# Mamba stage: the B rows of VectorE's drives, from PSUM rows made by one-hot matmuls to the spread SBUF tile

**Profiler page.** How to read it: one execution, slowest core, us unless ns; L and a number is a source line. 1 busy time by engine, 2 the same in 40 slices (tenths; PEclk the granted TensorE clock), 3 DMA queues, 4 the chain that set the end, 5 groups by cost and what they waited for, 6 DMA issues and landing times. The chain is left out here.

```text
span 5455.2 us, 49103 instructions
## 1 busy us (share of the span) xinstructions
PE 4518.1 (83%) x16564; PEld 2926.1 (54%) x16564; DVE 3527.0 (65%) x3752; ACT 2658.4 (49%) x5696; POOL 3045.2 (56%) x1535
## 2 busy tenths in 40 slices
PE   5667988878888888888888888888888888888877
PEld 4555467676775445555454545455545455554543
DVE  3343321222221888888888888888888888888872
ACT  1111122222223666666666656666666666666641
POOL 1000000000000888888888888888888888888870
PEclk7566965755558899989999989999989999989996
DMA  1000000000001222222222222322221212222210
GB/s 53 1 1 20 0 7 1 22 1 16 1 1 38 81 111 76 110 74 97 89 102 84 91 94 75 111 77 109 76 109 74 111 75 111 75 89 96 90 53 13
DMA packets 51734, 342.83 MB, mean 63 GB/s; under 512 B 19911, under 2 KB 29808, under 8 KB 34908
## 3 DMA queue, kind: packets, MB, share of 16 engines
q1 hardware_dynamic: 51484, 339.69, 16.8%
HBM read 336.42 MB, written 3.24 MB: 62 GB/s over the span
## 5 line engine op out<-in xcount | busy, mean ns | idle before, releaser
L1585 POOL TENSOR_TENSOR m_hid<-m_hid,m_bcs 128x864 f32<-128x864 f32 x1024 | 2145.1, 2102 | 518.2 <-DVE m_hid L1579 509.0
L1579 DVE TENSOR_TENSOR_SCAN m_hid<-ps,m_hid 128x864 f32<-128x864 f32 x1024 | 1979.6, 1947 | 111.3 <-ACT ps L1521 86.3
L1521 ACT ACTIVATE ps<-m_dt,m_a_neg 128x280 f32<-128x280 f32 x3072 | 1355.2, 485 | 809.3 <-DVE m_hid L1579 804.6
L1605 PE MATMUL ps<-m_hid,ident 128*128 128x512 f32 (+1 forms) x4096 | 1730.2, 557 | 10.7 <-POOL m_hid L1585 10.7
L1605 PEld LDWEIGHTS ps<-m_hid,ident 128*128 128x128 f32 x4096 | 825.0, 203 | 730.0 <-issue 568.0
L1569 POOL TENSOR_TENSOR m_hid<-m_dtu,m_bcs 128x864 f32<-128x864 f32 x448 | 902.2, 2014 | 193.9 <-DMA m_bcs<-bc_rows 193.9
L1548 PE MATMUL ps<-m_proj,ident 80*128 80x288 f32 x1024 | 417.3, 508 | 359.1 <-issue 303.5
L262 POOL COPY at_xt<-xn 96x216 f32<-96x216 f32 x33 | 12.0, 363 | 1217.0 <-PE ps L316 538.1
L1561 DVE TENSOR_TENSOR m_hid<-m_dtu,ps 128x864 f32<-128x864 f32 x512 | 523.6, 1033 | 121.3 <-PE ps L1548 121.3
L1548 PEld LDWEIGHTS ps<-m_proj,ident 80*128 80x128 f32 x1024 | 218.6, 232 | 544.0 <-issue 494.8
L386 ACT ACTIVATE at_pt<-ps 108x432 f32<-108x432 f32 x132 | 68.8, 530 | 721.9 <-PE ps L331 718.0
(11 more groups left out here) (257 smaller groups left out, 5083.1 us busy)
## 6 DMA issues: line engine op xcount, KB each, us to landing
m_bcs<-bc_rows SPq DMA_DIRECT2D x128, 2304.0 KB, 12.0
m_w_next<-in_m_w_scan SPq DMA_DIRECT2D x16, 313.5 KB, 14.2
m_w_in<-in_m_w_in SPq DMA_DIRECT2D x16, 288.0 KB, 8.2
m_w_gate<-in_m_w_in SPq DMA_DIRECT2D x16, 288.0 KB, 3.4
patches<-in_patches SPq DMA_DIRECT2D x6, 576.0 KB, 6.5
moe_w<-in_moe_w SPq DMA_DIRECT2D x2, 1296.0 KB, 10.9
f_w<-in_f_w SPq DMA_DIRECT2D x4, 576.0 KB, 4.6
bc_rows<-m_proj SPq DMA_DIRECT2D x64, 36.0 KB, 1.5
```

Source lines behind the costliest of these rows:

```text
L1521: last = act.activation(d[:, :, 1:], images(dt[:, q % 2, j, :])[:, :, 1:], ACT.Exp, scale=a_neg[:, j, n:n + 1])
L1579: dve.tensor_tensor_scan(v, wide(DECAY + 2 * (n % 2)), v, 0.0, ALU.mult, ALU.add).then_inc(scanned.sem, 1)
L1585: pool.tensor_tensor(hid[:, n, :, :], hid[:, n, :, :], bc(bcs[:, q % 2, ST + n:ST + n + 1, :], [128, JC, Q4]), ALU.mult).then_inc(read_out ...
L1605: last = pe.matmul(wide(YB)[:, lo:hi], ident[:, :], v[:, lo:hi], start=False, stop=n == ST - 1, skip_group_check=True)
```

**Timings so far.**

- time, median of 3 (lowest to highest): 5456.63 us (5447.79 to 5459.11)
- profiled execution: its own time, its span: 5456.95 us, 5455.2 us
- granted TensorE clock, mean of the span: 0.832
- busy: TensorE (PE): 4518.1 us (83%)
- busy: VectorE (DVE): 3527.0 us (65%)
- busy: GpSimd (POOL): 3045.2 us (56%)
- busy: ScalarE (ACT): 2658.4 us (49%)
- scans (L1579), 1,024: 1979.6 us, 1.947 each
- reads (L1585), 1,024: 2145.1 us, 2.102 each; 518.2 us idle before them
- GpSimd drives (L1569), 448: 902.2 us, 2.014 each
- VectorE drives from PSUM (L1561), 512: 523.6 us, 1.033 each; 121.3 us idle before them
- row matmuls (L1548), 1,024 for 512 rows: 417.3 us; 359.1 us idle before them
- from 3000 to 3500 us: busy DVE, POOL, PE: 423.89, 423.73, 422.99 us

**Task.**

```python
def norm(x, w):
    return x * lax.rsqrt(jnp.mean(x * x, axis=-1, keepdims=True) + 1e-5) * w

def mamba_layer(x, p):                    # x: (32, 36, 192); 384 channels, 16 states, 16 layers
    in_w, cw, cb, xp_w, dtw, dtb, a_log, dp, ow, nw = p
    u, z = jnp.split(norm(x, nw) @ in_w.T, 2, axis=-1)
    u = silu(causal_conv(u, cw, cb))      # 4 taps
    proj = u @ xp_w.T
    dt_r, Bm, Cm = proj[..., :48], proj[..., 48:64], proj[..., 64:]
    dt = softplus(dt_r @ dtw.T + dtb)
    A = -jnp.exp(a_log)
    # for every image, along its 36 tokens, for each of the 16 states n:
    #   h = exp(dt_t * A) * h + (dt_t * u_t) * B_t      <- dt*u*B is the "drive"
    #   y_t = sum over n of h * C_t
    y = selective_scan(u, dt, A, Bm, Cm, dp)            # + u * dp
    return x + (y * silu(z)) @ ow.T
```

**Patch.** The one-hot matmuls are removed together with their waits and their semaphore, and all nine drives of VectorE read their row of B from `bcs`, as one of them and GpSimd's drives did before. The projection to `proj` gets a wait of its own on `added`, which the removed row 6 had stood for.

```diff
--- before.py
+++ after.py
@@ -1244,8 +1244,6 @@
             PR = DR + SP
             JQ = JC * Q4
             DRIVE_DVE = (0, 1, 4, 6, 7, 8, 13, 14, 15)
-            ROW_BANK = {0: 1, 1: 0, 6: 1, 7: 1, 8: 1, 13: 0, 14: 1, 15: 0}
-            ROWS = tuple(ROW_BANK)
             DRIVE_POOL = (2, 3, 5, 9, 10, 11, 12)
             POOL_STEP = {1: 5, 3: 9, 5: 10, 7: 11, 9: 12, 12: 2 + ST, 14: 3 + ST}
             NDD, NDP = len(DRIVE_DVE), len(DRIVE_POOL)
@@ -1286,7 +1284,7 @@
                 z_made, z_ready = S("m_z_made"), S("m_z_ready")
                 proj_made, proj_copied, dt_made, stepped, dtu_made = (S("m_proj_made"), S("m_proj_copied"), S("m_dt_made"),
                                                                       S("m_stepped"), S("m_dtu_made"))
-                bc_out, b_spread, c_spread, b_row = S("m_bc_out"), S("m_b_spread"), S("m_c_spread"), S("m_b_row")
+                bc_out, b_spread, c_spread = S("m_bc_out"), S("m_b_spread"), S("m_c_spread")
                 decayed, driven_dve, driven_pool, scanned, read_out, y_summed = (
                     S("m_decayed"), S("m_driven_dve"), S("m_driven_pool"), S("m_scanned"), S("m_read_out"), S("m_y_summed"))
                 gated, out_made, added = S("m_gated"), S("m_out_made"), S("m_added")
@@ -1424,6 +1422,8 @@
                         pe.wait_ge(w_mid_got.sem, w_mid_got.at(32 * (l + 1)))
                         if after_first(P):
                             pe.wait_ge(normed.sem, normed.at(min(P + 2, QUARTERS) if isinstance(P, int) else P + 2))
+                        if after_first(P - 1):
+                            pe.wait_ge(added.sem, added.at(P - 1))
                         for j in range(JC):
                             last = pe.matmul(ps[:PR, WB, :Q4], w_mid[:, j, 0:PR], u[:, q % 2, j, :],
                                              start=j == 0, stop=j == JC - 1)
@@ -1522,43 +1522,12 @@
                                               scale=a_neg[:, j, n:n + 1])
                     last.then_inc(decayed.sem, 1)
 
-                def spread_row(pe, Q, q, n):
-
-                    pe.wait_ge(proj_copied.sem, proj_copied.at(Q + 1))
-                    if n == 6:
-                        pe.wait_ge(z_ready.sem, z_ready.at(Q + 1))
-                        if after_first(Q):
-                            pe.wait_ge(added.sem, added.at(Q))
-                    if n in (7, 8):
-                        pe.wait_ge(driven_dve.sem, driven_dve.at(NDD * Q + DRIVE_DVE.index(n)))
-                    if n == 13:
-                        pe.wait_ge(conv.sem, conv.at(3 * (min(Q + 3, QUARTERS) if isinstance(Q, int) else Q + 3)))
-                        pe.wait_ge(stepped.sem, stepped.at(min(Q + 2, QUARTERS) if isinstance(Q, int) else Q + 2))
-                        pe.wait_ge(driven_dve.sem, driven_dve.at(NDD * Q + DRIVE_DVE.index(8) + 1))
-                    if n == 15:
-                        pe.wait_ge(driven_dve.sem, driven_dve.at(NDD * Q + DRIVE_DVE.index(13) + 1))
-                    if n == 0:
-                        if after_first(Q):
-                            pe.wait_ge(driven_dve.sem, driven_dve.at(NDD * (Q - 1) + DRIVE_DVE.index(14) + 1))
-                        else:
-                            pe.wait_ge(conv.sem, conv.at(6))
-                    if n == 1 and after_first(Q):
-                        pe.wait_ge(driven_dve.sem, driven_dve.at(NDD * Q))
-                    row = DR + n
-                    pe.matmul(ps[:, WB + ROW_BANK[n], :Q4], bc(ident[:PR, row:row + 1], [PR, 128]), proj[:, q % 2, :],
-                              start=True, stop=True).then_inc(b_row.sem, 1)
-
                 def drive_dve(dve, Q, q, n):
                     dve.wait_ge(dtu_made.sem, dtu_made.at(Q + 1))
                     if after_first(ST * (Q - 1) + n + 1):
                         dve.wait_ge(y_summed.sem, y_summed.at(ST * (Q - 1) + n + 1))
-                    if n in ROWS:
-                        dve.wait_ge(b_row.sem, b_row.at(len(ROWS) * Q + ROWS.index(n) + 1))
-                        row = ps[:, WB + ROW_BANK[n]:WB + ROW_BANK[n] + 1, :Q4]
-                    else:
-                        dve.wait_ge(b_spread.sem, b_spread.at(16 * (Q + 1)))
-                        row = bcs[:, q % 2, n:n + 1, :]
-                    dve.tensor_tensor(hid[:, n, :, :], dtu[:, q % 2, :, :], bc(row, [128, JC, Q4]),
+                    dve.wait_ge(b_spread.sem, b_spread.at(16 * (Q + 1)))
+                    dve.tensor_tensor(hid[:, n, :, :], dtu[:, q % 2, :, :], bc(bcs[:, q % 2, n:n + 1, :], [128, JC, Q4]),
                                       ALU.mult).then_inc(driven_dve.sem, 1)
 
                 def drive_pool(pool, Q, q, n):
@@ -1729,11 +1698,8 @@
                                 sum_y(pe, Q, q, 0)
                                 if norm:
                                     Norm.mean(pe, Q + 2, (q + 2) % 4)
-                                spread_row(pe, Q, q, 6)
                                 sum_y(pe, Q, q, 1)
-                                spread_row(pe, Q, q, 7)
                                 sum_y(pe, Q, q, 2)
-                                spread_row(pe, Q, q, 8)
                                 sum_y(pe, Q, q, 3)
                                 if more:
                                     Prepare.mid_proj(pe, P, p, l if q < 3 else l + 1)
@@ -1746,16 +1712,9 @@
                                     Prepare.u_proj(pe, Q + 2, (q + 2) % 4, l + 1 if q >= 2 else l)
                                 for n in range(7, 10):
                                     sum_y(pe, Q, q, n)
-                                spread_row(pe, Q, q, 13)
-                                spread_row(pe, Q, q, 14)
                                 sum_y(pe, Q, q, 10)
-                                spread_row(pe, Q, q, 15)
                                 sum_y(pe, Q, q, 11)
-                                if more:
-                                    spread_row(pe, P, p, 0)
                                 sum_y(pe, Q, q, 12)
-                                if more:
-                                    spread_row(pe, P, p, 1)
                                 sum_y(pe, Q, q, 13)
                         pe.wait_ge(cleared.sem, cleared.at(1))
                         Norm.mean(pe, 0, 0)
@@ -1764,8 +1723,6 @@
                         Prepare.dt_proj(pe, 0, 0)
                         Norm.mean(pe, 1, 1)
                         Prepare.u_proj(pe, 1, 1, 0)
-                        spread_row(pe, 0, 0, 0)
-                        spread_row(pe, 0, 0, 1)
                         layer(0, False)
                         for l in range(1, LAYERS - 1):
                             layer(l, False)
```

**After the run.** Slower: a run takes 7.3% more time than it did.

| | before | after |
|---|---|---|
| time, median | 5456.8 us | 5854.58 us (5852.1 to 5855.3) |
| ratio, 95% interval | | 1.0731 (1.0713 to 1.0750) |
| profiled span | 5455.2 us | 5852.1 us |
| granted TensorE clock, mean | 0.832 | 0.778 |
| gate projection (L1364 / L1362), 1,024 matmuls | 245.4 us | 417.6 us |

The account below looks back on a forecast made before the run. The prediction took a chain through VectorE and TensorE back to the taps to bound each quarter, no single engine. Drives, rows and GpSimd's hindrance gave 0 to -0.6 us, clock +1: about +0.75 net, times 64 +48: 5505 us, range 5415 to 5635.

Parts of the forecast that it names:

- two costs: Per quarter of the Mamba stage: VectorE's drives lengthened from 1.03 to about 1.38 us, and TensorE's low clock, average +1 us.
- Five drives, 0.35 us each, +1.75 us per quarter: VectorE between taps and gate projection: five drives, reading SBUF, go from 1.03 to about 1.38 us each, +1.75 us.
- the hindrance on GpSimd only: GpSimd's reads beside a VectorE drive from SBUF: two take 4.81 us against 4.00; eight more drives add 6.5 us per quarter.
- Clock: up to +3.4 us, on average +1: Gate projection on TensorE, with little work before it, may begin at the low clock: up to +3.4 us, average +1.
- Rows 6, 7 and 8 at 0.8 us each: -2.4 us: TensorE's part of the chain: the matmuls for these three rows, about 0.8 us each, go, -2.4 us per quarter.
- Sum 6 then waits for POOL, and most of what PE gains is lost: TensorE's sum 6 waits for hindered GpSimd, which has 8 us idle per quarter; most of TensorE's gain is lost.

**Why the prediction was wrong.**

The forecast was 5505 us, with 5635 as the upper end; measured were 5854.6. The direction was right, and of the two costs that it named both were there, each sized far too small. The first also rested on a misread row: 1.38 us was taken as the length of a VectorE instruction, and it was a wait and a length.

**The main cause.** VectorE's drive now has both inputs in SBUF, and such an instruction and GpSimd's reads and drives take turns. This delays VectorE by 4.55 us per quarter between the convolution taps and the gate projection. TensorE, which waits for these drives and for GpSimd's reads and has lost its one-hot matmuls, falls to its 1.2 GHz clock and needs 4.06 us more from the gate projection to the gate, VectorE's multiplication behind it. Less 2.34 us won elsewhere, that is 6.27 us, times 64 = 401 us (398 measured). The operand alone does it: with all one-hot matmuls left in the program and only the drives turned to SBUF, the kernel took 5858.0 us; without these matmuls but with the operand taken from a PSUM bank (which held other numbers than B), 5514.2 us. That the low clock is a cost of its own shows where extra matmuls kept it up: the changed kernel with them took 5600.1 us.

**"Five drives, 0.35 us each, +1.75 us per quarter"**: this step failed: the term was mis-sized, and that segment grew by 4.55 us. The 1.38 us of the one drive from SBUF in the trace of before was read as its duration. It was a wait plus a duration: GpSimd had started a read at 3052.07, which ended some 2.0 us later, and the drive begun at 3053.62 ended at 3055.00, 0.92 us after it. Undisturbed, a drive from SBUF takes 1.03 us, as one from PSUM does (252 of the 576 in the changed kernel, 1.03 to 1.06); behind a GpSimd instruction that has just started it takes 2.77. All 324 that began during a GpSimd multiplication ended 0.91 to 0.95 us after its end. The five took 9.63 us together instead of 5.15. The prediction saw the hindrance on GpSimd only (4.81 us for two reads instead of 4.00) and did not ask what it did to VectorE. The Trainium skill says in "SBUF — State Buffer", section "Who interferes with whom", that a VectorE instruction with two SBUF inputs contends with a GpSimd instruction that reads SBUF, and that the one that issues first makes the other wait for its whole instruction; the ends 0.92 us apart agree with it.

**"Clock: up to +3.4 us, on average +1"**: the second step that failed, at 4.06 us. The mechanism was right: with the one-hot matmuls gone and the drives on time (operand from a PSUM bank), the stretch from gate projection to gate grew by 3.37 us, from 7.09 to 10.46. But the average of +1 took it to hit some quarters, and it hit every one: the gate projection took over 4 us in all 61 quarters of the changed kernel, against 14 of 61 before. Late drives alone do the same; with all one-hot matmuls kept and the operand in SBUF it was again 61 of 61. And the low clock also holds in the two sums behind the projection (4.81 us, against 3.07), which the bound of 3.4 had left out. Keeping the clock up with 20 matmuls per quarter whose result nobody reads, laid before the gate projection, all else as in the changed kernel, brought 5854.6 to 5600.1 us. The Trainium skill, "TensorE: Matmul & The Clock Gate", section "What's actually happening", states that the throttled state is the default and that activity releases it; the granted clock of 0.50 in the idle stretch and of 1.00 behind these extra matmuls agrees.

**"Rows 6, 7 and 8 at 0.8 us each: -2.4 us"**: near in size, in part by luck. From the gate to the taps the quarter became shorter by 2.34 us, but with all one-hot matmuls kept and only the operand changed by 1.00 us too, and with only these three drives changed by 1.75. The 0.8 us is an average that has row matmuls at the low clock in it; in the trace of before these three took 0.65 to 0.72 us. **"Sum 6 then waits for POOL, and most of what PE gains is lost"**: wrong; in the changed kernel sums 5 and 6 (at 3035.92 in one quarter) and the input projection behind them (at 3038.93) follow the work ahead of them without idle time, so without a wait for GpSimd. With only these three drives turned to SBUF and their matmuls gone, the kernel took 5380.3 us, faster than before by 80.

**How the loss divides.** With the clock kept up and turn-taking left, the kernel is slower than before by 5600.1 - 5461.9 = 138 us; with turn-taking gone and the low clock left, by 5514.2 - 5460.4 = 54 us. These do not add up to 398, for each of the three kernels also holds a gain from the gate to the taps, of 1.65, 2.46 and 2.34 us per quarter, and the first one has the clock up in more quarters than the kernel before (0.77 us). By segments the costs are nearly independent: turn-taking costs 4.55 us per quarter (291 us) at either clock, and the low clock 3.37 us (216 us) with the drives on time and 4.06 us (260 us) with them late. Only the difference of 0.69 us, 44 us in all, is there because both come together. What a clock that never falls would be worth without turn-taking is not settled: the extra matmuls tried there still left 7.69 us from gate projection to gate, against 6.3 at full clock.

**What to carry to other kernels.**

Where VectorE and GpSimd share the elementwise work, the place of VectorE's second operand decides whether they run beside each other. A row in PSUM bought with a matmul of 0.8 us saved far more than it cost for the five drives between taps and gate projection (5380.3 us with them from PSUM, 5854.6 with all from SBUF); for the other three it cost 80 us. An instruction that is longer in one place of the trace than its form warrants should be laid beside the other engine's start and end before its length is used as a price. Work taken from TensorE ahead of a part of the chain that TensorE itself carries must be weighed against the clock it will have there; here matmuls that wait for the late engine did not keep it up, and matmuls that wait for no drive did once they reached up to the gate projection (0.26 us idle before it; with 2.68 us left idle they gained nothing).

**What the runs showed that was not expected.**

Adding matmuls that nobody reads made a kernel faster twice: by 254 us (5854.6 to 5600.1) and by 156 us (5514.2 to 5358.0, with the operand from a PSUM bank).

Four kernels with clearly different work on TensorE have the same mean quarter, 61.43 to 61.44 us: the changed one, and those with the operand in SBUF and all one-hot matmuls kept, with the five for rows 13, 14, 15, 0 and 1 kept, or with 14 extra matmuls per quarter, too few to reach up to the gate projection. Yet in the one with all kept the segments differ: 9.82 us from gate projection to gate and 26.67 from there to the taps, instead of 11.15 and 25.33. In each of the four the granted clock also goes through the same steps in every quarter: in the changed kernel 40.96 us at full clock and 20.48 us at the low one, over and over, which add up to the 61.44 us. In the kernel before and in the ones that took 5514.2 and 5600.1 us the steps are not the same in every quarter. So the kernel may be keeping step with its clock; that this holds the period is not shown, as no run tests it. Among these four kernels a change of TensorE's work had no effect on the time, and so equal times did not show that the clock was harmless.
